# Float32 operands in the modulation matmul, and attention weights loaded by GpSimd's queue

## What was changed

The modulation stage takes its weights as float32, in 16 transfers of 256 KB per step on SyncE's queue, into half-step slots; its stationary operand is float32 too, made anew on VectorE for each of the 16 matmuls of a step, in two buffers. The attention weights are loaded whole by GpSimd's queue, which casts them to bf16 on the way, without staging buffers or VectorE's casts; the first event's load waits for nothing, the second's for the cosine table. A constant of ones is written earlier.

```diff
@@ -174,8 +174,8 @@
     lrec = K.sb("lrec", [16, 1024], F32, KB(198.5))
     sm2 = K.sb("sm2", [128, 1024], F32, KB(202.5))
     smr = K.sb("smr", [1, 2048], F32, KB(198.5))
-    mring = K.sb("mring", [128, 2 * NKC * 512], BF16, KB(111))
-    smat = K.sb("smat", [128, NKC * 128], BF16, KB(143))
+    mring = K.sb("mring", [128, 2 * 8 * 512], F32, KB(111))
+    smt = K.sb("smt", [128, 256], F32, KB(17.5))
     idn4 = K.sb("idn4", [128, 512], F32, KB(147))
     t_ang = K.sb("t_ang", [64, 2048], F32, KB(149.25))
     t_u = K.sb("t_u", [64, 2048], F32, KB(157.25))
@@ -279,6 +279,7 @@
         e.memset(wsc[:, :], 0.0)
         e.memset(consts[:, 3:4], 1e-6)
         e.memset(consts[:, 8:9], 0.5)
+        e.memset(onesf128[:, :], 1.0)
         e.memset(tab[:, 1:2], 10000.0)
         return e.memset(onesb[:, :], 1.0)
     st("vector", _consts)
@@ -364,34 +365,45 @@
     st("scalar", lambda e: e.activation(out=modv[:, 112:128], in_=modv[:, 96:112],
                                         func=AF.Silu), waits=[(sLD, w_cvec)])
     w_silu = sSE.n
-    for kc in range(NKC):
-        st("vector", lambda e, kc=kc: e.tensor_scalar_mul(
-            out=smat[:, kc * 128:(kc + 1) * 128], in0=onesb[:, :],
-            scalar1=modv[:, 112 + kc:113 + kc]),
-           waits=[(sSE, w_silu), (sVE, w_consts)] if kc == 0 else [],
-           inc=(sVE if kc == NKC - 1 else None))
-    w_smat = sVE.n
-
     mod_mm_base = sMM.n
+    w_mload = {}
+    w_smb = {}
+    w_modtt = 0
+    mod_mm_n = {}
     for j in range(24):
-        st("gpsimd", lambda e, j=j: e.dma_start(
-            out=mring[:, (j % 2) * NKC * 512:((j % 2) + 1) * NKC * 512], in_=wmod_d[j]),
-           waits=[(sMM, mod_mm_base + j - 1)] if j >= 2 else [],
-           inc=(sM0 if j % 2 == 0 else sM1), inck=16)
-    w_modtt = 0
-    for j in range(24):
-        wld = 16 * (j // 2 + 1)
-        sMp = sM0 if j % 2 == 0 else sM1
-        slot = mring[:, (j % 2) * NKC * 512:((j % 2) + 1) * NKC * 512]
-        for kc in range(NKC):
-            st("tensor", lambda e, kc=kc, slot=slot: e.matmul(
-                psE[:, :], smat[:, kc * 128:(kc + 1) * 128],
-                slot[:, kc * 512:(kc + 1) * 512],
-                start=(kc == 0), stop=(kc == NKC - 1)),
-               waits=(([(sMp, wld), (sVE, w_smat)] +
-                       ([(sVE, w_modtt)] if j >= 1 else []))
-                      if kc == 0 else []),
-               inc=(sMM if kc == NKC - 1 else None))
+        for h2 in range(2):
+            hs = 2 * j + h2
+            sMp = sM0 if hs % 2 == 0 else sM1
+            for kk in range(8):
+                st("sync", lambda e, j=j, h2=h2, kk=kk, hs=hs: e.dma_start(
+                    out=mring[:, (hs % 2) * 4096 + kk * 512:
+                              (hs % 2) * 4096 + (kk + 1) * 512],
+                    in_=wmod_d[j][:, h2 * 8 + kk, :]),
+                   waits=([(sMM, mod_mm_n.get(hs - 2, 0))] if kk == 0 else []),
+                   inc=sMp, inck=16)
+            w_mload[hs] = sMp.n
+            for kk in range(8):
+                kc = h2 * 8 + kk
+                sl2 = smt[:, (kc % 2) * 128:(kc % 2 + 1) * 128]
+                w_smb[(j, kc)] = st("vector", lambda e, kc=kc, sl2=sl2: e.tensor_scalar_mul(
+                    out=sl2, in0=onesf128[:, :],
+                    scalar1=modv[:, 112 + kc:113 + kc]),
+                    waits=([(sSE, w_silu), (sVE, w_consts)]
+                           if (j == 0 and kc == 0) else []) +
+                          ([(sMM, mod_mm_n.get(("t", j, kc - 2),
+                                               mod_mm_n.get(("t", j - 1, 14 + kc), 0)))]
+                           if (j > 0 or kc >= 2) else []))
+                st("tensor", lambda e, j=j, kc=kc, kk=kk, hs=hs, sl2=sl2: e.matmul(
+                    psE[:, :], sl2,
+                    mring[:, (hs % 2) * 4096 + kk * 512:
+                          (hs % 2) * 4096 + (kk + 1) * 512],
+                    start=(kc == 0), stop=(kc == NKC - 1)),
+                   waits=[(sVE, w_smb[(j, kc)])] +
+                         ([(sMp, w_mload[hs])] if kk == 0 else []) +
+                         ([(sVE, w_modtt)] if kc == 0 and j >= 1 else []),
+                   inc=sMM)
+                mod_mm_n[("t", j, kc)] = sMM.n
+            mod_mm_n[hs] = sMM.n
         wmm = sMM.n
         w_modtt = st("vector", lambda e: e.tensor_tensor(out=sm2[:, 0:512], in0=psE[:, :],
                                                          in1=idn4[:, :], op=ALU.mult),
@@ -605,38 +617,27 @@
     slots = [wsl, wsl2]
     sAs = [sA0, sA1]
 
-    scale_state["w_ones"] = st("vector", lambda e: e.memset(onesf128[:, :], 1.0))
     ev_ld = {}
     ev_done = {}
-
-    stg_state = {"ci": 0, "cast": {}}
 
     def emit_ev_load(ev):
         i = ev_index[ev]
         sl = slot_of[ev]
-        wcred = ([(sMM, ev_done[events[i - 2]])] if i >= 2 else
-                 [(sSE, w_h)])
+        sA = sAs[sl]
+        wcred = [(sMM, ev_done[events[i - 2]])] if i >= 2 else []
+        if i == 1:
+            wcred = wcred + [(sSE, w_cos)]
         if ev[0] == "V":
-            srcs = [(wv_d[ev[1]][:, c, :], c * 256) for c in range(16)]
+            g = ev[1]
+            st("gpsimd", lambda e, sl=sl, g=g: e.dma_start(
+                out=slots[sl][:, 0:4096], in_=wv_d[g]), waits=wcred, inc=sA, inck=16)
         else:
             h = ev[1]
-            srcs = ([(wk_d[h][:, 2 * c:2 * c + 2, :], c * 256) for c in range(8)] +
-                    [(wq_d[h][:, 2 * c:2 * c + 2, :], 2048 + c * 256) for c in range(8)])
-        for n, (sap, doff) in enumerate(srcs):
-            ci = stg_state["ci"]; stg_state["ci"] = ci + 1
-            sST = sST0 if ci % 2 == 0 else sST1
-            stg = sm2[:, 512 + (ci % 2) * 256: 512 + (ci % 2 + 1) * 256]
-            st("sync", lambda e, sap=sap, stg=stg: e.dma_start(out=stg, in_=sap),
-               waits=(wcred if n == 0 else []) +
-                     [(sVE, stg_state["cast"].get(ci - 2, 0))],
-               inc=sST, inck=16)
-            wst = sST.n
-            stg_state["cast"][ci] = st("vector", lambda e, sl=sl, doff=doff, stg=stg:
-                                       e.tensor_copy(
-                out=slots[sl][:, doff:doff + 256], in_=stg),
-                waits=[(sST, wst)] +
-                      ([(sSE, w_cos)] if (i == 1 and n == 0) else []))
-        ev_ld[ev] = stg_state["cast"][stg_state["ci"] - 1]
+            st("gpsimd", lambda e, sl=sl, h=h: e.dma_start(
+                out=slots[sl][:, 0:2048], in_=wk_d[h]), waits=wcred, inc=sA, inck=16)
+            st("gpsimd", lambda e, sl=sl, h=h: e.dma_start(
+                out=slots[sl][:, 2048:4096], in_=wq_d[h]), inc=sA, inck=16)
+        ev_ld[ev] = sA.n
 
     emit_ev_load(events[0])
     emit_ev_load(events[1])
@@ -665,7 +666,7 @@
                         psE[:, 0:256], h_sb[:, kc * T + kkc * 128: kc * T + kkc * 128 + 128],
                         slots[sl][:, kc * 256:(kc + 1) * 256],
                         start=(kc == 0), stop=(kc == NKC - 1)),
-                       waits=(([(sVE, ev_ld[v_ev]), (sSE, w_ln1_last_sq)]
+                       waits=(([(sAs[sl_v], ev_ld[v_ev]), (sSE, w_ln1_last_sq)]
                                if kkc == 0 else []) +
                               ([(sVE, w_vgrp_evac[g])] if (kc == 0 and kkc > 0) else
                                [(sVE, w_vgrp_evac[g - 1] if g > 0 else 0)]
@@ -692,7 +693,7 @@
                     pst, slots[sl][:, kc * 128:(kc + 1) * 128],
                     h_sb[:, kc * T + tkc * 512: kc * T + (tkc + 1) * 512],
                     start=(kc == 0), stop=(kc == NKC - 1)),
-                   waits=([(sVE, ev_ld[kq_ev])] +
+                   waits=([(sAs[sl_kq], ev_ld[kq_ev])] +
                           ([(sSE, hrope.get((h, tkc - 1), 0))] if tkc > 0 else
                            [(sSE, hrope.get((h - 1, "q1"), 0))]))
                    if kc == 0 else [],
@@ -847,8 +848,7 @@
             in_=bnc_d[48 + h:49 + h, 0:1024].broadcast_to((128, 1024))),
            waits=[(sLR, w_lrw)] + ([(sVE, w_ynorm)] if h >= 2 else
                                     [(sVE, scale_state["fold"][-1]
-                                      if scale_state["fold"] else 0),
-                                     (sVE, ev_ld[events[-1]])]),
+                                      if scale_state["fold"] else 0)]),
            inc=sRB, inck=16)
         wrb = sRB.n
         w_ynorm = st("vector", lambda e, h=h, rb=rb: e.tensor_tensor(
```

## The program it belongs to

```python
x = L0_attn_x                                   # (4, 2048, 2048) float32
mod = (_silu(L0_c) @ L0_wmod).reshape(L0_c.shape[0], 6, 1, -1)   # wmod (2048, 12288)
sa, ca, ga, sb, cb, gb = (mod[:, 0], mod[:, 1], mod[:, 2], mod[:, 3], mod[:, 4], mod[:, 5])
ga = (2 * (ga >= 0) - 1) * jnp.maximum(jnp.abs(ga), 0.25)
gb = (2 * (gb >= 0) - 1) * jnp.maximum(jnp.abs(gb), 0.25)
h = _layernorm(x, axis=-1) * (1 + ca) + sa
x = x + ga * _L0_attn_ref(h, wq, wk, wv, wo)    # 16 heads of 128, rotary positions, softmax
h = _layernorm(x, axis=-1) * (1 + cb) + sb
x = x + gb * _L0_ffn_ref(h, w1, w2, w3)         # w1, w2 (8192, 2048), w3 (2048, 8192)
# inside _L0_ffn_ref each of w1, w2, w3 is made ternary:
#   scale = 1.0 / clip(mean(|w|), 1e-5);  clip(round(w * scale), -1, 1) / scale
```

## The kernel as it stood

| what | value |
|---|---|
| time, median of 2 runs | 8740.88 us (8739.9 to 8741.87) |
| the profiled execution's own time | 8730.65 us |
| its span (core 0, the slowest) | 8729.0 us |
| spans of the 8 cores | 8673.2 to 8729.0 us |
| busy: TensorE matmul, VectorE, ScalarE | 39%, 33%, 35% of the span |
| DMA, mean over the span | 78 GB/s |
| chain that ended last | DMA 25%, VectorE 22%, ScalarE 21%, TensorE 17%, issue 8% |

### One profiled run, no edit

How to read it: one execution, slowest core, us unless ns; L and a number is a source line. 1 busy time by engine, 2 the same in 40 slices (tenths; PEclk the granted TensorE clock), 3 DMA queues, 4 the chain that set the end, 5 groups by cost and what they waited for, 6 DMA issues and landing times.

```text
span 8729.0 us, 57082 instructions; the slowest of 8 cores (8673.2 to 8729.0 us)
## 1 busy us (share of the span) xinstructions
PE 3399.4 (39%) x12512; PEld 1349.1 (15%) x12512; DVE 2882.2 (33%) x4193; ACT 3055.8 (35%) x4011; POOL 29.9 (0%) x60
## 2 busy tenths in 40 slices
PE   2424424444334252610366665663111111155544
PEld 1102202212112020200122222221000000011111
DVE  3242111121112121148433333334666666511111
ACT  0132232322422332126433333333555555422222
POOL 0000000000000000000000000000000000000000
PEclk8656656666677686855687877776555555566667
DMA  9602242222422423310122222221111111133333
GB/s 157 118 27 77 77 126 86 68 82 83 125 77 78 135 78 106 90 59 17 44 87 87 87 87 87 87 86 40 33 33 33 33 33 33 45 106 106 104 106 102
DMA packets 440592, 681.47 MB, mean 78 GB/s; under 512 B 50051, under 2 KB 246662, under 8 KB 437120
## 3 DMA queue, kind: packets, MB, share of 16 engines
q1 hardware_dynamic: 432192, 610.71, 22.8%
q0 software_dynamic: 8064, 67.11, 4.5%
HBM read 693.97 MB, written 50.51 MB: 85 GB/s over the span
## 4 chain that ended last, share of the span: by engine, by line
DMA 25%; DVE 22%; ACT 21%; PE 17%; issue 8%; SPq 5%; DVEq 1%; ACTq 1%; POOLq 0%
DMA wfl<-w 12%; DVE sm L256 6%; ACT tmpb L250 5%; PE ps L1396 4%; DMA rbc<-w 3%; PE ps L664 3%; DMA mring<-wmod 2%; PE ps L691 2%; PE ps L902 2%; DVE ternB L1167 2%; DMA sm<-wq 2%; ACT esb L805 2%; DMA sm<-wk 2%; ACT sgntmp L1160 1%; ACT sgntmp L1157 1%
## 5 line engine op out<-in xcount | busy, mean ns | idle before, releaser
L1396 PE MATMUL ps<-q3c,ternA 128*128 128x512 bf16 x2048 | 793.9, 568 | 1910.6 <-DVE ternA L1373 1910.6
L250 ACT ACTIVATE tmpb<-sm,consts 128x512 f32<-128x512 f32 x1120 | 808.5, 722 | 172.8 <-DVE sm L256 118.6
L256 DVE SCALAR_TENSOR_TENSOR sm<-tmpb,sm 128x512 f32<-128x512 f32 x1120 | 775.1, 692 | 205.7 <-ACT tmpb L250 134.5
L1184 PE MATMUL ps<-q,ternA 128*128 128x512 bf16 x2048 | 573.5, 449 | 360.0 <-DVE ternB L1167 360.0
L794 PE MATMUL ps<-qsb,ksb 128*128 128x512 bf16 x512 | 220.6, 443 | 1258.2 <-ACT esb L805 1172.6
L1396 PEld LDWEIGHTS ps<-q3c,ternA 128*128 128x128 bf16 x2048 | 260.3, 133 | 2444.3 <-issue 2411.5
L1365 ACT ACTIVATE terntmp<-wfl,wsc 128x512 f32<-128x512 f32 x256 | 184.7, 721 | 1147.9 <-DMA wfl<-w 1083.2
L1373 DVE TENSOR_TENSOR ternA<-terntmp,sgntmp 128x512 bf16<-128x512 f32 x256 | 177.2, 692 | 1195.3 <-ACT sgntmp L1370 1195.3
L587 ACT ACTIVATE wfl<-wfl 128x1024 f32<-128x1024 f32 x256 | 270.4, 1056 | 660.8 <-DMA wfl<-w 654.8
L1195 PE MATMUL ps<-q,ternB 128*128 128x512 bf16 x2048 | 452.5, 379 | 0.0
L1164 DVE TENSOR_TENSOR ternA<-terntmp,sgntmp 128x2048 bf16<-128x2048 f32 x64 | 146.7, 2292 | 797.6 <-ACT sgntmp L1157 747.6
(11 more groups left out here) (198 smaller groups left out, 4566.5 us busy)
## 6 DMA issues: line engine op xcount, KB each, us to landing
wfl<-w SPq DMA_DIRECT2D x1024, 256.0 KB, 4.4
rbc<-w SPq DMA_DIRECT2D x256, 256.0 KB, 4.3
wfl<-w SPq DMA_DIRECT2D x512, 128.0 KB, 2.3
mring<-wmod POOLq DMA_DIRECT2D x24, 2048.0 KB, 17.7
q3c<-q3s SPq DMA_DIRECT2D x384, 128.0 KB, 2.2
sm<-wv SPq DMA_DIRECT2D x128, 128.0 KB, 2.3
sm<-wk SPq DMA_DIRECT2D x128, 128.0 KB, 2.3
sm<-wq SPq DMA_DIRECT2D x128, 128.0 KB, 2.3
```

The costliest lines, as they stand in the source:

```text
L250: sws[j] = st("scalar", lambda e, ch=ch, src_u=src_u: e.activation(out=ch["bb"], in_=src_u, func=AF.Sign, bias=consts[:, 8:9]), waits=[(sV ...
L256: e.scalar_tensor_tensor(out=ch["tb"], in0=ch["bb"], scalar=-(k / 2.0), in1=src_u, op0=ALU.mult, op1=ALU.add),
L1184: e.matmul((psU0 if th == 0 else psU1)[:, 0:512], tA[:, kc * 128:(kc + 1) * 128], q12[:, kc * OWN + th * 512: kc * OWN + (th + 1) * 512], ...
L1396: tsl=tsl: e.matmul(psx[:, 0:512], tsl[:, di * 128:(di + 1) * 128], qsl[:, th * 512:(th + 1) * 512], start=(k3 == 0), stop=(k3 == NFC - 1)),
```

## A guess before measuring

Attention's weight staging and the modulation stage were both taken to lie on the path that sets the end. The sum was 8741 - 520 (attention) + 174 (modulation) = 8395 us, range 8260 to 8580.

## Timing with the edit

The kernel now needs 4.4% less time.

The changed kernel takes 8358.33 us (median of 11 runs, 8292.43 to 8444.87) against 8713.11 us before (median of 10, 8695.44 to 8751.03): a ratio of 0.956, 95% interval 0.9534 to 0.9586. The ratio leaves out the runs in which the cores of one die took longer at a lower granted clock; the seven of the changed kernel that stay have a median of 8337.41 us. By the ratio the gain is 0.044 x 8713 = 383 us. The profiled execution took 8342.91 us, its span on the slowest core, core 1, is 8341.4 us.

A forecast was written before the change was run, and what follows sets the result against it.

The forecast's parts named there:

- Both terms: Attention gains 520 us from its weight loads; the modulation stage loses 174 us.
- The chunk loads stand behind the staged weights in SyncE's queue: Attention, after a head's last q projection: 27 us of staging transfers and casts until the first scale load.
- The same staging holds VectorE, and with it the rotary copies: Attention, after the value projection: rope copies held from 2445 to 2473 us, about 10 us of it projection running anyway.
- the 22 us for each of 24 weight loads: Attention: gain taken for each weight load when staging goes, 520 us in all.
- GpSimd's loads, issued a whole event ahead, should hide: Attention weights on GpSimd's queue: transfers hide, though they compete with each head's 24 scale chunks; no size given.
- The modulation's loss: Modulation stage: 24 steps of 19 us instead of 11.8, 17 of them float32 loads; 456 us, 174 more.
- the prediction's aside: Modulation: four passes per float32 matmul, 14.5 us for 16, a step about 17 us; sum hardly moves.
- The way to the other side: Modulation steps reach 30 us, 437 more in all; slowed scale loads give back half the gain: 8918 us; slower, chance 0.06.

## Afterwards

### Why the prediction was right

The main cause of the gain (0.956 of before, which is 383 us) is that the attention weights left SyncE's queue and VectorE. With the attention half alone the kernel took 8189.28 us, 0.9368 of before, 553 us less; the float32 half gives about 168 us of that back. The prediction had 520 us, 174 us and 8395 us in all; 8358.33 us was measured. Both terms came near, but what they were made of did not, so that part of the nearness is luck.

- **"The chunk loads stand behind the staged weights in SyncE's queue": right, but half of the gain and not three quarters.** Scores wait for ScalarE, and ScalarE takes 24 chunks of absolute sums before the exponentials of each head. That wait was 1172.6 us before and 821.5 us after. With nothing changed but the chunk loads, put on GpSimd's queue, it was 922.8 us and the kernel took 0.9675 of before, 284 us less. The prediction's 27 us behind a head's last q projection would make 378 us in the 14 heads that still have a weight load to issue there. In the other direction, letting each head's first chunk load wait for the weights again, without any cast, raised the wait to 947.4 us and the time by 123 us.
- **"The same staging holds VectorE, and with it the rotary copies": right, and the other half of the gain.** The prediction's 18 us behind each of eight value projections make 144 us; what moving the chunk loads alone left of the 553 us is 269 us. The k projection's wait for its PSUM buffer was 199.5 us before and 51.6 us after. It stayed at 212.2 us when only the chunk loads were moved, and stood at 254.7 us when staging and casts came back on GpSimd's queue. By the medians of the eight cores, what goes only with staging and casts is 156 us of this wait, 84 us of the scores' wait (901 us with the chunk loads moved alone, 817 us in the changed kernel; what holds them was not traced), 28 us before the first value projection (it starts 258 us after the last modulation matmul, and 230 us after it in the changed kernel, where its weights are loaded early) and 22 us of the value projections' waits for VectorE (112 and 90 us).
- **So the 22 us for each of 24 weight loads came out right as a sum, 520 us against 553, of one part too large and one too small.** The slowest cores do not show it well: in the kernel before, the two slowest cores had a granted clock of 0.68 in the attention part and the other six 0.72; in the changed kernel all had 0.77 or 0.78. From the end of modulation to the first output projection the slowest core of each profile shows a gain of 614 us, the medians 568 us.
- **"GpSimd's loads, issued a whole event ahead, should hide": right.** These loads landed in 5.4 to 9.5 us (medians of the three kinds), and TensorE's largest waits show none for these weights.
- **The modulation's loss: the size was near, its reason was not, so the nearness is luck.** The prediction took a step as 17 us of transfers and 2 us of hand-off, 19 us, and gave the float32 matmuls no time of their own. The transfers alone need 14.9 us: that is the step when the same loads feed matmuls that read only the upper 16 bits. The step was 21.0 us on the slowest profiled core because 16 float32 matmuls take 18.4 us there, against 3.63 us in bf16. The one idle stretch per step, in most steps 2.5 us for the PSUM read and the next operand, was sized well.
- **The four passes.** The Trainium skill (FP8 and Floating Point Precision, TensorE Precision Notes) counts four passes through the array for true float32. The trace agrees where nothing else holds TensorE: with the operands made once, eight float32 matmuls took 7.11 us at a granted clock of 1.00, 0.89 us each, against 0.227 us for a bf16 matmul (3.63 us for 16), a factor of 3.9. By that price the prediction's aside gave 14.5 us for 16; in the changed kernel they took 16.1 us for 15 on a core whose granted clock was 0.93 over the stage, and 18.55 us for 16 on one at 0.76. The aside's conclusion, that the sum would hardly move, does not hold: the matmuls and not the transfers filled the step.
- **The way to the other side, 30 us a step and half the gain lost, did not happen, but its matmuls were not far off.** It priced the 16 float32 matmuls at 22 us, four times the 5.56 us at a stage's start; the slowest core took 18.4 us, midway between that and the 14.2 us of freely fed matmuls at a granted clock of 1.00. Its late transfers came in few steps: the idle stretch before a step was at most 4.5 us. And the chunk loads were not slowed by the weights beside them: a piece of 256 KB landed in 4.3 to 4.4 us in both kernels (medians).

### What to carry to other kernels

In a queue that takes its transfers in program order, a small staged transfer that waits for a consumer holds everything behind it: look for what stands behind it on the queue, and behind its casts on the casting engine, and price both by the idle time of the last engine, not by the bytes. A sum that comes out near says little about its parts: here each of the two waits needed a run of its own, and they turned out about equal. Before a matmul operand is made float32, price the passes as well as the bytes: here the bytes cost 14.9 us a step and the matmuls 18.4 on the slowest core. When two halves of a change pull apart, time each alone: without its float32 half this change takes 0.9368 of before instead of 0.956.

### What the runs showed of the hardware that had not been expected

The float32 stage ran at different granted clocks on different cores of one execution, with the same instructions. The busy view of the changed kernel from 90 to 430 us, core 1 and then core 2 (columns as above: the clock is the third number from the end):

```profile
core 1: us, PE busy (x) PEld busy (x) DVE busy (x) ACT busy (x) POOL busy (x), PEclk, DMA share, GB/s
90.00:430.00 340.00, 295.46 (x512) 116.07 (x512) 95.31 (x288) 0.00 (x0) 0.00 (x0) 0.76 0.71 196
```

```profile
core 2: us, PE busy (x) PEld busy (x) DVE busy (x) ACT busy (x) POOL busy (x), PEclk, DMA share, GB/s
90.00:430.00 340.00, 277.38 (x584) 100.33 (x584) 108.14 (x327) 0.00 (x0) 0.00 (x0) 0.93 0.73 224
```

Core 2 did 584 records in the time of core 1's 512. Before the stage TensorE had been idle for 85 us on both. Taken in 340 stretches of 1 us, core 1's granted clock stood at 0.81 of full speed in 249 and at 0.50 in 53; core 2's stood at 1.00 in 284 and at 0.50 in 35 (1.00 and 0.50 are the levels of 2.4 and 1.2 GHz). So core 1 was not only longer at the half rate: while it was busy it mostly had a level between the half and the full one, which core 2 did not hold in this stretch. Cores 0, 6 and 7 went as core 1, core 3 as core 2, and cores 4 and 5 had both upper levels. The stage took 445 us on core 2 and 505 us on core 1, and which cores were fast changed from run to run: two of eight here, six of eight with staging put back. What decides it was not tested.

The loads of the modulation were faster when they cast. The busy view of the kernel before from 90 to 370 us:

```profile
90.00:370.00 280.00, 135.73 (x376) 46.91 (x375) 31.69 (x46) 0.00 (x0) 11.61 (x22) 0.68 0.97 165
```

A cast to bf16 is counted by the bytes written, so 165 GB/s are 330 GB/s of float32 read, at a DMA share of 0.97, through GpSimd's queue in transfers of 2 MB (as written). Through SyncE's queue into float32 buffers, in transfers of 256 KB, it was 279 GB/s at 0.93, with the matmul in one pass. Queue, size and cast differ together here; which of them counts was not tested.
